# One core, four layers: context folded into the first cross-attention's projection, and the last one's set-up moved into the feed-forward before it

**Profile.** One profiled execution on the slowest core, in us unless ns is written; L12 is line 12 of the kernel. 1 busy time (PEld: TensorE's weight loads), 2 busy tenths in 40 slices (PEclk: granted clock), 3 DMA queues, 4 the chain that ended last, 5 costly groups with the idle time before them and its releaser, 6 DMA issues. The chain is left out here.

```text
span 1580.5 us, 29205 instructions
## 1 busy us (share of the span) xinstructions
PE 1374.3 (87%) x9356; PEld 1078.7 (68%) x9357; DVE 1021.4 (65%) x2721; ACT 757.9 (48%) x1809; POOL 525.3 (33%) x576
## 2 busy tenths in 40 slices
PE   6968999999999999999998797979945599649993
PEld 4746787777787777877876455757633367549993
DVE  5457677767767777777774764448877679562223
ACT  2325555655665565566565334117656366313331
POOL 4242222222222232322321206525633534225551
PEclk9989999999999999999999798999977599969997
DMA  8000000000000000000000444262010000102224
GB/s 330 7 1 1 1 1 1 0 1 0 0 28 17 21 1 1 0 0 0 0 1 29 188 187 148 96 225 108 2 41 1 6 1 2 54 29 67 66 65 170
DMA packets 29789, 74.95 MB, mean 47 GB/s; under 512 B 7799, under 2 KB 13192, under 8 KB 27900
## 3 DMA queue, kind: packets, MB, share of 16 engines
q1 hardware_dynamic: 22876, 55.63, 9.4%
q0 software_dynamic: 6816, 18.14, 3.6%
HBM read 54.41 MB, written 20.88 MB: 48 GB/s over the span
## 5 line engine op out<-in xcount | busy, mean ns | idle before, releaser
L1124 PE MATMUL banks<-l_ffn_in_wqkv,l_ffn_hT 128*128 128x512 f32 x384 | 178.3, 600 | 0.0
L1207 PE MATMUL banks<-l_ffn_h2T,l_ffn_in_w 128*128 128x128 f32 x1408 | 175.7, 277 | 0.0
L1207 PEld LDWEIGHTS banks<-l_ffn_h2T,l_ffn_in_w 128*128 128x128 f32 x1408 | 167.0, 192 | 7.3 <-issue 5.7
L1336 ACT ACTIVATE l_ffn_work<-l_ffn_work,l_ffn_att_bias 128x256 f32<-128x256 f32 x256 | 126.4, 495 | 70.8 <-DVE l_ffn_att_bias L1492 70.8
L1365 ACT ACTIVATE l_ffn_gate<-banks,l_ffn_layer_cols 128x128 f32<-128x128 f32 x160 | 51.7, 364 | 183.5 <-PE banks L1207 170.3
L1124 PEld LDWEIGHTS banks<-l_ffn_in_wqkv,l_ffn_hT 128*128 128x128 f32 x384 | 68.1, 190 | 71.7 <-issue 71.6
L1058 POOL TENSOR_TENSOR l_ffn_rden_wide<-l_ffn_att_rden,ones 128x512 f32<-128x512 f32 x32 | 33.2, 1039 | 251.7 <-DVE l_ffn_att_rden L1503 251.7
L1215 PE MATMUL banks<-l_ffn_in_w,l_ffn_ff 128*128 128x256 f32 (+1 forms) x384 | 104.6, 388 | 0.0
L3027 POOL TENSOR_TENSOR L__probs<-L__probs,L__rec 128x1024 f32<-128x1024 f32 x32 | 60.9, 1902 | 100.2 <-DVE L__rec L2987 100.2
L1063 POOL TENSOR_TENSOR l_ffn_rstd<-l_ffn_ve,neg_half 128x1 f32<-128x1 f32 x32 | 20.2, 630 | 208.6 <-DVE l_ffn_ve L1529 208.6
L1373 ACT ACT_TABLE_LOAD x68 | 87.2, 1283 | 1.2
(11 more groups left out here) (449 smaller groups left out, 3369.2 us busy)
## 6 DMA issues: line engine op xcount, KB each, us to landing
l_plan_rows<-l_plan_pairs SPq DMA_DIRECT2D x16, 512.0 KB, 7.8
l_ffn_in_w<-in_L_w SPq DMA_DIRECT2D x2, 4096.0 KB, 16.9
l_ffn_in_down<-in_L_down SPq DMA_DIRECT2D x1, 4096.0 KB, 14.3
l_plan_pairs<-l_plan_rows SPq DMA_DIRECT2D x4, 1024.0 KB, 7.0
l_plan_table<-l_plan_rows SPq DMA_DIRECT2D x8, 512.0 KB, 2.8
l_ffn_in_wqkv<-in_L_wqkv SPq DMA_DIRECT2D x1, 3072.0 KB, 16.6
l_ffn_in_w<-in_L_w SPq DMA_DIRECT2D x4, 640.0 KB, 14.3
x_res<-in_x SPq DMA_DIRECT2D x4, 512.0 KB, 5.5
```

The costliest lines, as they stand in the source:

```text
L1124: mm = pe.matmul(ps[:, (Q, K, V)[n], :], hT[:, m.b, m.odd, ch, 1 - ch:P + 1 - ch], wqkv[:, bass.ds(m.layer, 1), ch, n * INNER:(n + 1) * IN ...
L1207: mm = pe.matmul(ps[:, HIDDEN[pair], to:to + P], w1[:, ch, at:at + P], h2T[:, ch, m.b, :], start=(j % 2, n, ch) == (0, 0, 0), stop=ch == D ...
L1336: ex = nc.scalar.activation(work[:, m.b, slot, :], work[:, m.b, slot, :], ACT.Exp, bias=bias[:, m.b, slot:slot + 1], scale=-1.0, accum_out ...
```

**Old kernel.**

| | us |
|---|---|
| median of 3 runs (lowest, highest) | 1573.24 (1573.12, 1577.18) |
| profiled execution | 1582.44 |
| its span, first to last instruction | 1580.5 |
| first cross-attention, turns and its closing part | 5.3 to 92 |
| quantised feed-forward | 1150.8 to 1246 |
| last cross-attention starts | 1246 |

**Computes.**

```
# first cross-attention: c = layernorm(x), q = context
s = (c @ w_c + b_c)[:, :, None] + (q @ w_q + b_q)[:, None, :] + einsum('bcd,bqd,d->bcq', c, q, w_cq) + b_cq
a = softmax(s, axis=2)
u = a @ q                                                  # [b, c, 256]
b_att = softmax(max(s, axis=2), axis=1); q2c = b_att @ c   # [b, 1, 256]
x = x + concat([c, u, c * u, c * q2c]) @ W_l.T + b_l       # W_l: [256, 1024]
# last cross-attention: 16 heads of 16
scores = Q K' / 4 - slope[h] * (query_pos - key_pos); scores[mask == 0] = -inf
e = exp(scores - max); attn = e / (1 + sum(e)); x = x + (attn @ V) @ W_o.T
```

**Change tried.** In the first cross-attention the probabilities are divided by their sum before they are transposed (`divide`, VectorE). `u @ W_l[256:512]` becomes `a @ (q @ W_l[256:512])`: the bracket, `ctx_w`, is made once (`folded`), and only `c*u` is transposed and projected. The two outputs get a PSUM bank each, `aT` gets two buffers, and TensorE, ScalarE and VectorE have their turns written out. TensorE does the scores before the transposed probabilities.

The last cross-attention's set-up leaves its block and becomes methods of `Xattn`: the bf16 parts are made by GpSimd in the second block of the quantised feed-forward (pairs 1, 2, 3), SP stores them there; in the down projection's block SP loads the rows, TensorE makes keys and values first, VectorE does the two memsets, V1, and in steps 1 to 6 keys, values and mask. Tiles for it are carved from a `c_all` that now belongs to `Xattn`. The middle cross-attention calls the same methods in its own block.

```diff
 # l0_xattn, tensor
                 def probs_transposed(it):
-                    pe.wait_ge(s.probs_ready.sem, s.probs_ready.at(it, 2))
+                    pe.wait_ge(s.scaled.sem, s.scaled.at(it))
...
+                def folded():
+                    for ch in range(DCH):
+                        mm = pe.matmul(ps[MIX_T][:, 0:D], e.ctxT[:, ch, :, :], w_l[:, 2 + ch, :], start=ch == 0, stop=ch == DCH - 1)
+                    mm.then_inc(s.kT_ready.sem, 1)
...
                 def mix_transposed(it):
                     pe.wait_ge(s.mix_ready.sem, s.mix_ready.at(it))
+                    pe.wait_ge(s.mixT_ready.sem, s.mixT_ready.before(it))
                     for b in range(BATCH):
-                        for k in range(4):
-                            mm = pe.transpose(ps[MIX_T + b][:, k * P:(k + 1) * P],
-                                              uv[:, b, k // 2, (k % 2) * P:(k % 2 + 1) * P], e.ident[:])
+                        for ch in range(DCH):
+                            k = b * DCH + ch
+                            mm = pe.transpose(ps[MIX_T][:, k * P:(k + 1) * P], cu[:, b, ch * P:(ch + 1) * P], e.ident[:])
...
                 def project(it):
                     pe.wait_ge(s.x_done.sem, s.x_done.before(it))
                     for b in range(BATCH):
-                        for k in range(4):
-                            mm = pe.matmul(ps[OUT][:, own], uvT[:, b, k, :], w_l[:, 2 + k, :], start=(b, k) == (0, 0), stop=k == 3,
-                                           skip_group_check=True)
+                        own = slice(b * CTX, (b + 1) * CTX)
+                        pe.matmul(ps[OUT + b][:, 0:D], aT[own, it % 2, :], ctx_w[own, :], start=True, stop=False)
+                    pe.wait_ge(s.mixT_ready.sem, s.mixT_ready.at(it))
+                    for b in range(BATCH):
+                        for ch in range(DCH):
+                            mm = pe.matmul(ps[OUT + b][:, 0:D], cuT[:, b * DCH + ch, :], w_l[:, 4 + ch, :], start=False, stop=ch == DCH - 1)
...
                     pe.wait_ge(e.loaded, e.loads)
+                    folded()
+                    pe.wait_ge(s.kT_ready.sem, s.kT_ready.at(0, 2))
 
                 def step(one, two, three, four):
+                    if three is not None:
+                        scores(three)
                     if two is not None:
                         probs_transposed(two)
-                    if three is not None:
-                        scores(three)
...
-                turns_of_tiles(pe, e.chain["pe"], first, step, depth=4)
+                unrolled(pe, e.chain["pe"], first, step)
 # l0_xattn, vector
+                def divide(it):
+                    v.wait_ge(s.probs_ready.sem, s.probs_ready.at(it, 2))
+                    dve.link(v.reciprocal(a_rec[:].unsqueeze(2), a_sum[:].rearrange("p (b t) -> p b t", b=BATCH)[:, :, it:it + 1]))
+                    v.tensor_tensor(a[:], a[:], a_rec[:].unsqueeze(2).broadcast_to((P, BATCH, CTX)), ALU.mult).then_inc(s.scaled.sem, 1)
...
                 def step(one, two, three, four):
+                    if two is not None:
+                        divide(two)
                     if three is not None:
                         maxima(three)
 # l2_ffn, second block
+            @block.sync
+            def _(sp):
+                following.store_parts(sp)
...
                     if after:
                         scale(after)
                         rounded(after)
+                    if now.it == 1:
+                        following.query_in_parts(p, position, left)
+                    if now.it == 2:
+                        following.slopes_in_parts(p, position, left)
+                    if now.it == 3:
+                        following.keys_in_parts(p, position, left)
 # l2_ffn, down projection
+            @block.sync
+            def _(sp):
+                following.load_rows(sp)
...
                 def first(zero, one, two, three):
+                    following.products(pe)
                     down(zero)
...
                 def first(zero, one, two, three):
+                    v.memset(following.key_rows, 0.0)
+                    v.memset(following.query_rows[:], 1.0).then_inc(s.ones_set.sem, 1)
                     clip(zero)
+                    following.clear(v)
                     clip(one)
...
+                    at = zero.turn * FOUR + zero.slot
+                    if at == 1:
+                        following.take_keys(v)
+                    if at in (2, 3):
+                        following.spread_keys(v, at - 2)
+                    if at in (4, 5):
+                        following.take_values(v, at - 4)
+                    if at == 6:
+                        v.tensor_scalar(following.mask[:], following.mask_i[:], 0.0, MASKED, ALU.is_equal, ALU.mult)
 # Xattn, new
+    def in_parts(self, p, parts, of, left):
+        pool = self.e.chain["pool"]
+        for i in range(PARTS):
+            cast = p.tensor_copy(parts[:, i, :], of)
+            if i < PARTS - 1:
+                pool.link(cast)
+                pool.link(p.tensor_tensor(left, of, parts[:, i, :], ALU.subtract))
+                of = left
+        return cast
```

More of the change, by code:

```diff
@@ L501, in l0_xattn, with unrolled @@
         both = (s.c_kept, s.cT_kept, s.c_ready, s.cT_psum, s.cT_ready, s.scores_psum, s.max_ready, s.probsT_psum, s.probsT_ready,
-                s.mix_ready, s.out_psum, s.x_done, s.bias_added)
-        each = (s.probs_ready, s.mix_psum, s.mixT_psum, s.mixT_ready)
+                s.mix_ready, s.out_psum, s.x_done, s.bias_added, s.mixT_psum, s.mixT_ready, s.scaled)
+        each = (s.probs_ready, s.mix_psum)
+        begin(2, s.kT_ready)
         begin(1, *both)
         begin(2, *each)
-        C_BANK, SCORES, MIX, MIX_T, OUT, PROBS_T = 0, 1, 2, 4, 6, 7
+        C_BANK, SCORES, MIX, MIX_T, OUT, PROBS_T = 0, 1, 2, 4, 5, 7
+        def unrolled(engine, order, first, step):
+            order.begin(engine)
+            each_tile = [*range(TILES), None, None, None]
+            first(*each_tile[0:3])
+            for n in range(TILES):
+                step(*each_tile[n:n + 4])
         e.loads += 16
@@ L720, in first @@
                     maxima(one)
+                    divide(one)
                     v.wait_ge(s.ln_rstd.sem, s.ln_rstd.at(0, 2))
@@ new lines, in in_parts, with query_in_parts @@
+    def in_parts(self, p, parts, of, left):
[7 more added lines that the diff above has]
+        return cast
+    def query_in_parts(self, p, work, left):
+        pool = self.e.chain["pool"]
+        p.wait_ge(self.loaded, self.all)
+        pool.link(p.tensor_copy(work[0:ALL_TILES, :], self.query_pos[:]))
+        pool.link(self.in_parts(p, self.query_parts, work[0:ALL_TILES, :], left[0:ALL_TILES, :]))
@@ new lines, in products @@
+    def products(self, pe):
+        e, s, ps = self.e, self.e.s, self.e.ps
+        pe.wait_ge(self.loaded, self.all)
+        for half in range(2):
+            for ch in range(DCH):
+                mm = pe.matmul(ps[self.KEYS][:, half * P:(half + 1) * P], self.wk[:, ch, half * P:(half + 1) * P],
+                               e.ctxT[:, ch, :, :], start=(half, ch) == (0, 0), stop=ch == DCH - 1, skip_group_check=True)
+        mm.then_inc(s.prep_psum.sem, 1)
+        for b in range(BATCH):
+            for ch in range(DCH):
+                mm = pe.matmul(ps[self.VALUES][:, b * D:(b + 1) * D], e.ctxT2[:, ch, b, :, :], self.wv[:, ch, :],
+                               start=(b, ch) == (0, 0), stop=ch == DCH - 1, skip_group_check=True)
+        mm.then_inc(s.prep_psum.sem, 1)
@@ new lines, in clear, with take_keys @@
+    def clear(self, v):
+        self.cleared = self.e.chain["dve"].mark(v.memset(self.V1, 0.0))
+        v.wait_ge(self.loaded, self.all)
+        self.quartered = self.e.chain["dve"].mark(v.tensor_tensor(self.own_quarter[:], self.own_head[:, 0:XH // 4], self.own_head[:, XH // 4:], ALU.add))
+    def take_keys(self, v):
+        s, dve = self.e.s, self.e.chain["dve"]
+        v.wait_ge(s.prep_psum.sem, s.prep_psum.at(0, 1))
+        kp = self.e.ps[self.KEYS][:, 0:D].rearrange("p (a n) -> p a n", n=P)
+        kt = self.keysT.rearrange("p a b n -> p a (b n)")
+        if self.biased:
+            dve.link(v.tensor_tensor(kt, kp, self.bk[:].unsqueeze(2).broadcast_to((P, DCH, P)), ALU.add))
+        else:
+            dve.link(v.tensor_copy(kt, kp))
@@ L2945, in _ @@
-                kt = keysT[:].rearrange("p a b n -> p a (b n)")
                 if biased:
-                    dve.link(v.tensor_tensor(kt, kp, bk[:].unsqueeze(2).broadcast_to((P, DCH, P)), ALU.add))
-                else:
-                    dve.link(v.tensor_copy(kt, kp))
-                for half in range(2):
+                    given.clear(v)
+                    given.take_keys(v)
+                    for half in range(DCH):
+                        given.spread_keys(v, half)
                     for b in range(BATCH):
```

(7 more changed lines are left out.)

249 lines of the change are left out of this document (121 added, 128 removed).

**Estimate beforehand.** First cross-attention bound by TensorE, the last one's first scores by a DMA wait of 9.78 us. Terms -10.4+0.8+3.9-12.8 = -18.5 us gave 1563.9 profiled, 1554.8 for the median, range 1548 to 1562.

**Effect.** The kernel now needs 1.3% less time.

The changed kernel takes 1553.07 us (median of 4 runs, 1548.16 to 1556.09) against 1573.18 (4 runs, 1572.29 to 1577.18): a ratio of 0.987, 95% interval 0.985 to 0.9889. Forecast were 1554.8 us, range 1548 to 1562. The profiled execution took 1556.09 us, 26.35 less than that of before. The medians differ by 20.1. The other 6.2 us belong to the two executions and not to the change: before's profiled one lies 9.3 over its kernel's median, the changed kernel's 3.0.

What follows compares the result with a forecast made beforehand.

Steps and rivals of the forecast that it cites:

- First cross-attention: First stage's loop, tail and head together: -10.4 us, ends -7.5 and -13.5, the stage behind moving up whole.
- Head: Before the first cross-attention's loop: four added matmul records and a copy's wait, +0.8 us, from 0 to +1.6.
- steady turn: First cross-attention's loop: 5.85 us a turn in place of 7.41, from 5.2 of work plus waits of 0.25 and 0.4.
- Tail: First cross-attention, fifth projection's start to the last add: 16.0 us in place of 21.0, gain 5.0.
- Rival A: First cross-attention: TensorE drops to the lower clock, +21 us, 1594 us in all; chance 2%.
- Unrolling: Written-out loops of the engines in the first cross-attention: costed at nothing, since a steady turn has no idle at loop's end.
- rival B: First cross-attention: unrolled code fetched late among bulk loads until 45 us, costing 5 to 12 us, 1563 us; chance 5%.
- Hidden half: Quantised feed-forward: GpSimd's added small operations, 0.4 us each with link, make VectorE late: +0.8 us, from 0 to +6.
- Rival D: Hidden half: GpSimd's small conversions cost 0.6 us or more and every clip waits, +4 us, 1559 us; chance 12%.
- Down projection: Quantised feed-forward's down projection: start 2.5 us later, steps 1 to 6 add 1.4: +3.9 us, from +2.5 to +6.6.
- Rival C: Down projection: TensorE stays at the upper clock, product 0.78 us, 3.3 us back, 1551.5 us; chance 10%.
- Last cross-attention: Its head: first scores 12.4 us sooner without the set-up, plus 0.4 for an earlier clock: -12.8 us, ends 11.4 and 14.

Runs made afterwards that it cites:

- E1: Changed kernel with only its first cross-attention half (folded projection, written-out loops), the rest as before the change: 1563.8 us, ratio 0.9935 to the kernel before.
- E7: Changed kernel with VectorE's division of the probabilities put ahead of the previous tile's addition: 1551.83 us, ratio 0.9860 to the kernel before.
- E3: Kernel before with only the first cross-attention's loops written out on TensorE, ScalarE and VectorE: 1578.61 us, ratio 1.0029.
- E5: Kernel before with the first cross-attention's loops written out on TensorE and ScalarE, VectorE keeping its loop: 1573.98 us, ratio 1.0007.
- E6: Kernel before with the first cross-attention's loop written out on VectorE alone: 1578.77 us, ratio 1.0040.
- E9: Kernel before, loops kept, with 15 one-column memsets put ahead of VectorE's first work: 1575.09 us, ratio 1.0003.
- E10: Kernel before, loops kept, with 30 one-column memsets put ahead of VectorE's first work: 1581.53 us, ratio 1.0043.
- E11: Changed kernel with 24 one-column memsets put ahead of VectorE's first work: 1557.06 us, ratio 0.988 to the kernel before.
- E4: The changed kernel run again without any edit: 1552.92 us, ratio 0.9862 to the kernel before.
- E2: Changed kernel with only its quantised feed-forward and last-attention half, first cross-attention as before the change: 1562.68 us, ratio 0.9936 to the kernel before.

**Why the prediction was right, step by step.**

**First cross-attention, -10.4 forecast, -9.0 to the end of its turns, -8.3 with its closing part, -9.7 alone (E1).** Head: the first projection starts at 31.67, before 30.56, so +1.1 for +0.8 (`folded` is 2.07 us, the copy's wait 0.46). Its first turn is still 6.79 long. The four turns to the fifth projection take 23.99 us, before 29.64: -5.65 for -6.2. The steady turn is 5.73 for 5.85, and that close only because two misses offset each other: forecast were 5.2 of work and 0.65 of waits, measured 5.48 busy and 0.26 idle. Tail: 16.5 us for 16.0, -4.5 for -5.0. The wait that the change adds is where it was put, small, and E7 shows that the gap behind it is its twin. One term is missing from the forecast, which had the stage behind move up whole: the closing part gave back 0.7 at a lower clock. Rival A (the lower clock) is out: 1.00 in the turns. The ends of this part come to -7.0 and -13.8 by the text's own terms, not -7.5 and -13.5; nothing else hangs on them.

**Unrolling, forecast nothing.** This step was wrong as reasoning, and by luck the changed kernel shows no size for it. I looked for its cost in the stage that is unrolled, and for a late fetch among the bulk loads (rival B). The runs show a small gain there (1.3 us in E3), and elsewhere a cost from nothing to 0.4% by where VectorE's later code comes to stand (E3, E5, E6, E9, E10), in waits that hold transfers of the instruction queue. In the changed kernel neither extra stall appears; E11 brings them back. The Trainium skill ("Runtime: NRT & Kernel Launch", section "Instruction fetch mechanics"), by which I had called unrolling free, says in the same place that instructions come in blocks and that a branch to a block not held has to fetch it first. The traces agree with that half of the rule in what they show: transfers of the kind "instruction", one in a wait of 2.9 us at the loop's start and two in one of 5.6. I had used only the other half.

**Hidden half, +0.8 forecast, +0.2.** GpSimd's small conversions take 0.28 us and the subtractions 0.42, and six of them with their links 2.40, just the 2.4 taken. A lot of six and the scaling behind it end just ahead of VectorE's clip. The changed kernel's timeline, against the earlier trace rows:

```profile
1160.98 0.28 POOL L2745 CAST L_in_query_parts<-l_ffn_scratch 16x128 bf16<-16x128 f32 x1
1161.36 0.69 POOL L3314 TENSOR_SCALAR l_ffn_scratch<-L_in_c_all,l_ffn_xs 128x512 f32<-128x512 f32 x1
...
1162.09 0.43 DVE L3278 TENSOR_SCALAR l_ffn_scratch<-l_ffn_scratch 128x512 f32<-128x512 f32 x1
```

2.26 us were free there; the scaling ends at 1162.05, 0.14 later than the free time would have it, and nothing of this adds up beyond the 0.2. Rival D (0.6 or more each) is out.

**Down projection, +3.9 forecast, +1.9.** The term that was mis-sized most. In the first profile 1.96 of the start's 2.5 us came, for the value product took 2.37 us, before 3.62. But in E4, the same kernel, and in E2 and E11 it took 3.62 and the start came at +2.57, as forecast; the whole block still cost 1.8. So the start was right, and the steps were not: their 1.4 (the text works out 1.3 and adds 1.4) came as less than nothing, -0.1 in the first profile and -0.8 in E4. The forecast kept TensorE at the lower level through the block; in fact some of the first down products ran at the upper one (three at 0.93 for 1.57 us in the first profile), which offset the inserted VectorE work. That this is all of the difference was not measured apart. Rival C (the upper level throughout) is out: 0.50 from 1201 in the first profile. A down product at the upper level takes 0.93 us, not the 0.78 that C had. VectorE's two memsets in the changed kernel:

```profile
1191.79 0.91 DVE L3442 MEMSET L_in_c_all<- 128x1024 uint32 x1 [0.70 <-PEq L3337]
1193.08 1.76 DVE L3443 MEMSET L_in_query_rows<- 128x2048 bf16 x1 [0.37 <-issue]
```

I had 1.94 for each. The zeros were issued as 1024 four-byte elements and took 0.91 us, the ones as 2048 two-byte elements and took 1.76, 0.86 ns an element. The Trainium skill ("VectorE: DVE Perf Modes", section "Zero memsets can be issued as uint32 (trn2)") says just this of zeros; these rows agree, and its one cycle an element, at that page's 0.96 GHz, gives 2.1 us for the ones as an estimate where 1.76 was measured.

**Last cross-attention, -12.8 forecast, -12.0, and -10.8 for the whole second half (E2).** The 12.4 of the removed chain came as 12.0. The 0.4 for an earlier clock didn't: 0.50 is granted from 1229 to 1240 us and 0.72 over 1240 to 1250, so the first scores still run at the lower level.

The sum was -18.5 by the forecast, -18.2 in the touched parts of the profile, -20.1 and -20.5 between medians (E4). That -18.5 and -18.2 lie so near is partly luck: the first part gave 2.1 less than forecast, the down projection cost 2.0 less, the hidden half 0.6 less and the head gave 0.8 less. The last 2 us are not settled: the interval of the ratio is 6 us wide.

**What to carry to other kernels.**

Read a saving where its stage has its last wait, and check it by each half alone: here 9.7 and 10.8 us added up to 20.5. A written-out loop, or any edit that changes the number of instructions ahead of a loop, can cost microseconds in a stage that it doesn't touch: compare the untouched stages too, look for idle time that ends in "issue" at the start of their loops, and ask the DMA view of that stretch for transfers of the kind "instruction". Take a clock effect from more than one profile of the same kernel: here the value product took 2.37 us in one and 3.62 in the next, at the same cost of the block. Work put on a half-idle TensorE may pay for part of itself by raising the clock; here it did when it was kept together.

**What the hardware showed.**

Thirty VectorE memsets that ran while VectorE had nothing to do made the kernel 0.43% slower (0.28 to 0.58%), through two waits at a loop's start, some 235 and 330 us later, that grew from 2.9 and 3.1 to 5.6 us each and hold two transfers of the instruction queue where one was. Fifteen made no difference. Before's own profile shows waits of 2.9 and 3.1 us in the first two such turns, and about 0.6 in later ones (at 515 and 607 us). A stall of 0.9 us on VectorE cost more than itself where TensorE then ran its next four matmuls in 3.49 us in place of 1.88.

The wait behind the same loop's end varies between executions of one kernel: 5.51 us in the changed kernel's first profile, 3.33 in its second (E4), for the same instruction. That is 2.2 us of the 3 by which the first profiled execution lies over its median. E3 and E10 have the 5.51 too, the other profiles 3.33 or 3.34; neither length goes with a transfer on queue 14, so this wait is another thing, and its cause stays open.
